# A first stage with bf16 mask products, fewer loads awaited at its opening, and second-attention scores that use a second PSUM bank for a tile's steps 1 and 3

### What does this kernel compute?

```python
# layer 1
q, k, v = split(x @ Wq + bq), split(x @ Wk + bk), split(x @ Wv + bv)
att = softmax(where(causal, q @ k.T / sqrt(16), -inf))
x = layernorm(x + layernorm(concat(att @ v) @ Wo + bo) * gamma + beta)
# layer 2
scale = maximum(mean(abs(weight)), 1e-5)
x = layernorm(x + x @ (clip(round(weight / scale), -1, 1) * scale).T)
# layer 3
q, k, v = heads(x @ Wq1.T), kv_heads(x @ Wkv.T)
q, k = rotary(q / norm(q)), rotary(k / norm(k))
att = softmax(where((cols <= rows) & (cols > rows - 128), q @ k.T / 4, -inf))
x = layernorm(x + concat(att @ v) @ Wproj.T)
# layer 4: attention of 8 heads of 128 whose values and outputs are gated sums over 8 experts
x = layernorm(x + routed(x))
```

### What was edited?

The mask is one 128 x 128 bf16 block instead of a float32r one of 128 x 384, and its product, with a bf16 identity, has 128 columns instead of 256. TensorE, ScalarE and VectorE wait at the opening for x and five loads (identity, wq, wk, bq, bk); the other fourteen are awaited where they are first used. The ternary weight is made at places 38 to 42 of the first sequence, from a weight that now lies in x3, and the sum for it goes through bank 4. The two large clears move from VectorE to GpSimd, and a third memset with them. In the first sequence, chunks 1 and 3 use xhl as their buffer, and the first pair is loaded at place -17 instead of -4. Steps 1 and 3 of a tile of the second attention put their scores in bank 7 instead of bank 6.

```diff
         ident = sb("ident", [P, P])
-        identr = sb("identr", [P, P], F32R)
-        cmask = sb("cmask", [P, 3 * P], F32R)
+        identb = sb("identb", [P, P], BF16)
+        cmask = sb("cmask", [P, P], BF16)
         tscale = sb("tscale", [P, 2])
...
         gates_out = sb("gates_out", [P, FH, 2, NT, E])
-        wt = pT[:, 0, 0:DK * D].rearrange("p (k n) -> p k n", k=DK)
-        ones = pT[:, 1, 0:P]
-        tri = pT[:, 2, 0:3 * P]
+        wt = x3[:, 0:DK, :]
+        ones = x3[:, DK, 0:P]
+        tri = gw[:, 0, 0:P]
...
+        first_loaded = sem("first_loaded")
         loaded = sem("loaded")
+        cleared = sem("cleared")
+        tern_ready = sem("tern_ready")
         const_v = sem("const_v")
...
-        LOADS = [(wq[:], dram["wq"]), (wk[:], dram["wk"]), (wv[:], dram["wv"]), (wo[:], dram["wo"]),
-                 (bq[:], dram["bq"]), (bk[:], dram["bk"]), (bv[:], dram["bv"].partition_broadcast(P)),
+        FIRST_LOADS = [(ident[:], dram["ident"]), (wq[:], dram["wq"]), (wk[:], dram["wk"]), (bq[:], dram["bq"]), (bk[:], dram["bk"])]
+        LOADS = [(wv[:], dram["wv"]), (bv[:], dram["bv"].partition_broadcast(P)), (wt, dram["wt"]), (wo[:], dram["wo"]),
                  (bo[:], dram["bo"].partition_broadcast(P)), (gamma[:], dram["gamma"].partition_broadcast(P)),
-                 (beta[:], dram["beta"].partition_broadcast(P)), (wt, dram["wt"]), (w1[:], dram["w1"]),
+                 (beta[:], dram["beta"].partition_broadcast(P)), (w1[:], dram["w1"]),
                  (wp[:], dram["wp"]), (wsel[:], dram["wsel"]), (cos[:], dram["cos"]), (sin[:], dram["sin"]),
                  (rank[:], dram["rank"].partition_broadcast(P)),
-                 (rscale[:], dram["route_scale"].partition_broadcast(P)), (ident[:], dram["ident"])]
+                 (rscale[:], dram["route_scale"].partition_broadcast(P))]
...
         LAST_AT = 329
+        SIDE_AT = (1, 3)
+        CLEAR_AT, SUM_AT, TERN_AT = 20, 38, 42
         GATE_PARTS = 19
...
             return STB[(7 * (g + 1) + (s if s < 3 else s + 1)) % 2]
+
+        def bank_of_step(k):
+
+            return WVB if k in SIDE_AT else SCB
...
+        def pieces(b, n):
+
+            return xhl[:, :, 0, :] if b == 0 and n % 2 else raw[:]
+
+        def stored(eng, b, n):
+
+            if b == 0 and n % 2:
+                eng.wait_ge(first_stored, 16 * (n // 2 + 1))
+            else:
+                eng.wait_ge(split_stored, 16 * (n // 2 + 1) if b == 0 else 16 * (4 * b - 2 + n + 1))
+
         @block.sync
...
             sp.dma_start(x_in[:], dram["x"][0].rearrange("(t p) d -> p t d", p=P)).then_inc(x_loaded, 16)
+            for dst, src in FIRST_LOADS:
+                sp.dma_start(dst, src).then_inc(first_loaded, 16)
             for dst, src in LOADS:
...
                         sp.dma_start(dram["qk"][which, :, c * P:(c + 1) * P, :].rearrange("a p t -> p a t"),
-                                     raw[:].bitcast(F32)).then_inc(split_stored, 16)
-                if 0 <= r + 4 < UNITS and (r + 4) % MAXIMA == 0:
-                    pair = (r + 4) // MAXIMA
+                                     pieces(b, n).bitcast(F32)).then_inc(first_stored if b == 0 and n % 2 else split_stored, 16)
+                soon = b == 0 and r == CHUNK_AT[1] + 3
+                if soon or 0 <= r + 4 < UNITS and (r + 4) % MAXIMA == 0 and (b or r > 0):
+                    pair = 0 if soon else (r + 4) // MAXIMA
                     g = b * PAIRS + pair
-                    sp.wait_ge(split_stored, 64 * b + (32 if pair < NT else 64))
+                    for n in range(2 if pair < NT else 4):
+                        stored(sp, b, n)
                     if g >= WINDOW:
...
                     else:
-                        sp.wait_ge(const_v, 16)
+                        sp.wait_ge(cleared, 3)
                     first = 2 * (g % WINDOW)
...
+            g_.memset(q4[:].bitcast(F32), 0.0).then_inc(cleared, 1)
+            g_.memset(k4[:].bitcast(F32), 0.0).then_inc(cleared, 1)
+            g_.memset(tri, 0.0).then_inc(const_p, 1)
             g_.memset(mhalf[:], -0.5).then_inc(const_p, 1)
             g_.memset(eps[:], LN_EPS).then_inc(const_p, 1)
-            g_.memset(tri, 0.0).then_inc(const_p, 1)
             g_.memset(zero[:], 0.0).then_inc(const_p, 1)
             pool.wait_ge(const_p, 4)
-            g_.affine_select(out=tri[:, P:2 * P], in_=tri[:, P:2 * P], compare_op=ALU.is_ge, fill=MASKED, base=0,
+            g_.affine_select(out=tri, in_=tri, compare_op=ALU.is_ge, fill=MASKED, base=0,
                              pattern=[[-1, P]], channel_multiplier=1).then_inc(const_g, 1)
-            all_loaded(pool)
+            pool.wait_ge(cleared, 2)
             pool.wait_ge(const_g, 1)
+            g_.memset(k4[MROW:MROW + 1].bitcast(F32), 1.0).then_inc(cleared, 1)
+            pool.wait_ge(cleared, 3)
...
                 if r == OUT_AT[0]:
+                    if b == 0:
+                        all_loaded(pool)
                     pool.wait_ge(res_loaded, 16 * b + 16)
...
             a = nc.scalar
-            all_loaded(act)
-            a.activation(identr[:], ident[:], ACT.Copy).then_inc(const_a, 1)
+            act.wait_ge(first_loaded, 16 * len(FIRST_LOADS))
+            a.activation(identb[:], ident[:], ACT.Copy).then_inc(const_a, 1)
             act.wait_ge(const_g, 1)
...
                         act.wait_ge(chunk_ps, 4 * b + n + 1)
-                        if 4 * b + n:
-                            act.wait_ge(split_stored, 16 * (4 * b + n))
-                        a.activation(raw[:, 0, :], ps[:, OTB, :], ACT.Identity,
+                        if b == 0 and n >= 2:
+                            stored(act, 0, n - 2)
+                        elif b:
+                            stored(act, *divmod(4 * b + n - 1, 4))
+                            if b == 1 and n == 0:
+                                stored(act, 0, 2)
+                        a.activation(pieces(b, n)[:, 0, :], ps[:, OTB, :], ACT.Identity,
                                      bias=(bk if which else bq)[:, c:c + 1]).then_inc(hi_ready, 1)
...
                             act.wait_ge(av1_ps, (e1 - RING1) // KV + 1)
-                        a.activation(p1T[:, e1 % RING1, :], ps[:, SCB, :], ACT.Exp, scale=ATT_SCALE).then_inc(exp1_ready, 1)
+                        a.activation(p1T[:, e1 % RING1, :], ps[:, bank_of_step(k), :], ACT.Exp, scale=ATT_SCALE).then_inc(exp1_ready, 1)
...
             v.memset(ones, 1.0).then_inc(const_v, 1)
-            v.memset(q4[:].bitcast(F32), 0.0).then_inc(const_v, 1)
-            v.memset(k4[:].bitcast(F32), 0.0).then_inc(const_v, 1)
-            dve.wait_ge(const_v, 6)
+            dve.wait_ge(const_v, 4)
             v.memset(vaug[:, :, :, HD:HD + 1], 1.0).then_inc(const_v, 1)
             v.memset(v1aug[:, :, :, HD:HD + 1], 1.0).then_inc(const_v, 1)
-            v.memset(k4[MROW:MROW + 1].bitcast(F32), 1.0).then_inc(const_v, 1)
-
-            all_loaded(dve)
+            dve.wait_ge(first_loaded, 16 * len(FIRST_LOADS))
             v.tensor_scalar(out=wq[:], in0=wq[:], scalar1=ATT_SCALE, scalar2=None, op0=ALU.mult).then_inc(scaled_w, 1)
             v.tensor_scalar(out=bq[:], in0=bq[:], scalar1=ATT_SCALE, scalar2=None, op0=ALU.mult).then_inc(scaled_w, 1)
-            v.tensor_reduce(out=tsum[:, 0:1], in_=wt.rearrange("p k n -> p (k n)"), axis=AX.X, op=ALU.add,
-                            apply_absolute_value=True).then_inc(const_v, 1)
-            dve.wait_ge(absum_ps, 1)
-            v.tensor_scalar(out=tscale[:, 1:2], in0=ps[:, 7, 0:1], scalar1=1.0 / (D * D), scalar2=LN_EPS,
-                            op0=ALU.mult, op1=ALU.max).then_inc(const_v, 1)
-            dve.wait_ge(const_v, 11)
-            v.tensor_scalar(out=tscale[:, 0:1], in0=tscale[:, 1:2], scalar1=0.5, scalar2=None, op0=ALU.mult).then_inc(const_v, 1)
-            v.tensor_scalar(out=tsum[:, 1:2], in0=tscale[:, 1:2], scalar1=-0.5, scalar2=None, op0=ALU.mult).then_inc(const_v, 1)
-            dve.wait_ge(const_v, 13)
-            v.tensor_scalar(out=tern[:], in0=wt, scalar1=tsum[:, 1:2], scalar2=None, op0=ALU.is_lt).then_inc(const_v, 1)
-            dve.wait_ge(const_v, 14)
-            v.scalar_tensor_tensor(out=tern[:], in0=wt, scalar=tscale[:, 0:1], in1=tern[:], op0=ALU.is_gt,
-                                   op1=ALU.subtract).then_inc(const_v, 1)
-            dve.wait_ge(const_v, 15)
-            dve.wait_ge(const_a, 2)
-            v.memset(pad[:], 0.0).then_inc(const_v, 1)
+
+            def ternary(b, r):
+                if b == 0 and r == CLEAR_AT:
+                    all_loaded(dve)
+                if b == 0 and r == SUM_AT:
+                    v.tensor_reduce(out=tsum[:, 0:1], in_=wt, axis=AX.XY, op=ALU.add,
+                                    apply_absolute_value=True).then_inc(tern_ready, 1)
+                if b == 0 and r == TERN_AT:
+                    dve.wait_ge(absum_ps, 1)
```

(42 more changed lines are left out.)

### What did one profiled run look like?

The page is one execution under the profiler, slowest core; times in us unless marked ns, Lnnn a source line. Parts: engine busy times, 40 slices in busy tenths (PEclk is TensorE's granted clock), DMA queues, the critical chain, the costliest instruction groups (busy, mean ns, idle before and its releaser), DMA issues. The chain is left out here.

```text
span 3296.2 us, 58442 instructions
## 1 busy us (share of the span) xinstructions
PE 3023.1 (92%) x15506; PEld 2343.6 (71%) x15506; DVE 2473.9 (75%) x6556; ACT 1582.6 (48%) x3806; POOL 1490.5 (45%) x2128
## 2 busy tenths in 40 slices
PE   5988989988876479999999999999999999999995
PEld 3555665656543268888888888888888888888884
DVE  4565676676553378888888888888888888888886
ACT  1456666667655234444444444444444444444444
POOL 0223343433332235555545545555555555555556
PEclk9999999999977589999999999999999999999998
DMA  3222212212100040111010110111010101011101
GB/s 96 87 70 70 69 54 80 78 54 68 45 23 23 26 174 25 38 55 38 25 67 26 38 56 37 38 54 38 25 63 29 38 25 67 25 38 54 38 36 66
DMA packets 61581, 169.71 MB, mean 51 GB/s; under 512 B 12432, under 2 KB 26128, under 8 KB 50704
## 3 DMA queue, kind: packets, MB, share of 16 engines
q1 hardware_dynamic: 61456, 168.28, 14.5%
HBM read 132.06 MB, written 35.65 MB: 51 GB/s over the span
## 5 line engine op out<-in xcount | busy, mean ns | idle before, releaser
L1553 PE MATMUL psB<-whl,cT 128*128 128x512 f32 x3120 | 777.0, 397 | 7.7 <-DVE vacc L1435 6.5
L1553 PE MATMUL psB<-whl,xhlB 128*128 128x512 f32 x3072 | 745.8, 392 | 0.3
L1553 PEld LDWEIGHTS psB<-whl,cT 128*128 128x128 f32 x3120 | 579.5, 188 | 146.2 <-DVE vacc L1435 10.3
L1553 PEld LDWEIGHTS psB<-whl,xhlB 128*128 128x128 f32 x3072 | 577.8, 188 | 128.4 <-DVE part L1431 1.7
L1363 ACT ACTIVATE weighted<-psB,go 128x256 f32<-128x256 f32 x1040 | 431.0, 470 | 384.7 <-PE psB L1553 379.4
L1317 POOL TENSOR_TENSOR total<-weighted 128x256 f32<-128x256 f32 x260 | 191.6, 737 | 854.5 <-ACT weighted L1363 820.4
L1435 DVE SCALAR_TENSOR_TENSOR vacc<-psB,gs,vacc 128x128 f32<-128x128 f32 x1536 | 435.5, 343 | 41.4 <-PE psB L1553 40.9
L723 DVE TENSOR_REDUCE nmx<-psA 128x1 f32<-128x128 f32 (+3 forms) x512 | 246.3, 485 | 286.7 <-PE psA L960 283.0
L1317 POOL TENSOR_TENSOR total<-total,weighted 128x256 f32<-128x256 f32 x520 | 400.8, 771 | 76.3 <-ACT weighted L1363 45.1
L1373 ACT ACTIVATE vhl<-vsum 128x128 fp32r<-128x128 f32 x256 | 79.6, 311 | 464.0 <-DVE vsum L1470 464.0
L548 ACT ACTIVATE pT<-psA 128x384 f32<-128x384 f32 (+1 forms) x384 | 199.7, 522 | 165.0 <-PE psA L983 135.0
(11 more groups left out here) (188 smaller groups left out, 5052.6 us busy)
## 6 DMA issues: line engine op xcount, KB each, us to landing
xhlB<-routed_input SPq DMA_DIRECT2D x65, 1024.0 KB, 4.8
stage<-in_wf SPq DMA_DIRECT2D x8, 2304.0 KB, 9.2
split_heads<-raw SPq DMA_DIRECT2D x32, 512.0 KB, 2.8
q<-split_heads SPq DMA_DIRECT2D x192, 64.0 KB, 2.2
k<-split_heads SPq DMA_DIRECT2D x192, 64.0 KB, 2.3
routed_input<-xhl SPq DMA_DIRECT2D x8, 1024.0 KB, 3.9
x_in<-in_x SPq DMA_DIRECT2D x8, 512.0 KB, 4.0
x<-in_x SPq DMA_DIRECT2D x8, 512.0 KB, 4.6
```

The costliest lines, as they stand in the source:

```text
L1553: last = mm(out, stationary(s), moving(m), start=(k == 0), stop=(k == n - 1))
```

### How fast was the old version?

| what | value |
|---|---|
| time, median of 3 runs | 3295.21 us (3288.07 to 3296.4) |
| the profiled execution: time, span | 3297.91 us, 3296.2 us |
| busy over the span: TensorE products, VectorE, ScalarE, GpSimd | 3023.1, 2473.9, 1582.6, 1490.5 us |
| TensorE busy from 240 to 360 us | 109.09 of 120 us |
| TensorE busy from 960 to 1080 us | 83.00 of 120 us, mean granted clock 0.77 |
| last of the 20 transfers of the opening issued | 11.27 us |
| first product of queries and keys of the row maxima | 45.13 us |
| mask products (identity by mask, 128 x 256) | 512, mean 289 ns of one, 148.2 us busy |

### Did it help?

The edit hardly moved the run time (-0.44%).

The change makes the kernel a little faster: 3281.09 us (3278.44 to 3282.48, 6 runs) against 3294.15 us (3288.07 to 3296.4, 6 runs), ratio 0.9956 with a 95% interval of 0.9945 to 0.9966. That is 13 us of the 45 forecast. A second measurement, in another job, gave 3277.96 against 3299.6 us, ratio 0.9936 (0.9922 to 0.9949), so 21.6 us.

What follows compares the result with a forecast made beforehand. TensorE was taken to bound the first stage up to about 900 us, with the second stage untouched. Opening 12, mask product 16 and scores 17 sum to 45 us, so 3250 us, 8 in 10 between 3222 and 3277.

Steps and rivals of the forecast that it cites:

- The opening, forecast as 12 us: Start of the kernel: with six awaited transfers instead of 20, transpositions begin near 7.5 us instead of 19.12; 12 us gained.
- The mask product, forecast as 16 us: First stage, 8 x 64 products of 0.12 us: half the columns save 0 to 31 us, taken as 16.
- The scores, forecast as 17 us: Second attention: score steps in a second bank lose 31 of 61.6 us of waits; after give-backs, 17 us gained.
- the normalisation of the tile before: Second attention, step 1 of the 24 later tiles: a new wait for this normalisation gives 7 us back.
- The tail, part of the same term: End of first stage, only the last sequence's second attention left: 0.69 us waits for exponentials at each score step, partly removed.

### Why was the prediction wrong?

**The outcome.** The forecast was 3250 us, 45 us below the kernel before, with a range from 3222 to 3277. It took 3281.1 us, so 13 us were gained (3294.2 to 3281.1), and 21.6 us in a second measurement. The direction was right, the size wrong by a factor of two to three. The main cause is that only the opening paid: alone it took 3274.8 us against 3295.5, a gain of 20.7 us. The two terms that were to come in each sequence, 33 of the 45 us, did not. The mask product, which was to add 16 us, took 7 us away (3281.95 us with opening and bf16 mask product). The second bank for the scores, which was to add 17 us, brought little or nothing (ratio to the kernel before 0.9962 without it, 0.9956 and 0.9936 with it).

The table sets two measures side by side: the gain in the median time against the kernel before in the same job, and the lead at the last unit, which is how much sooner the last unit of the row maxima begins in the profiled execution than in that of the kernel before (at 878.70 us).

| kernel | gain in time, us | lead at the last unit, us |
|---|---|---|
| opening alone | 20.7 | 15.6 |
| opening and bf16 mask product of 256 columns | 19.1 | 15.8 |
| opening and bf16 mask product of 128 columns | 13.6 | 13.5 |
| the full change, two measurements | 13.1 and 21.6 | 12.8 and 11.1 |
| the full change, first tiles in one bank | 21.2 | 18.6 |
| opening, no mask product | 41.4 | 36.1 |

Behind the last unit the profiled executions took 2404.9 to 2418.6 us, and two kernels that are alike there, the opening alone and the one with a bf16 mask product of 256 columns, took 2411.8 and 2418.6. So a difference of a few us in time is put down to a change in the units only as far as the lead shows it.

**The opening, forecast as 12 us: right in kind, too small.** The forecast had the last awaited transfer in by 7.3 us and the first transposition near 7.5; it came at 6.51 instead of 19.12, 12.6 us sooner. Another 5.6 us came behind it: the first unit of the row maxima began at 26.91 instead of 45.13, 18.2 us sooner. Of these, 3.6 are two projection chunks that took 1.95 us each where they had taken 3.75 before (three of the four chunks were slow before, one after), and 2.0 are a shorter wait for the load of the first pair (3.98 to 1.95 us), which no longer stands behind the third chunk. The slow chunks are slow by the clock, as the last section shows, and how many there are differs from one execution to the next; the lead at the first unit was 16.0 to 18.2 us. At the last unit 15.6 us of it were left with the opening alone. The rest of the 20.7 us, about 5, lies behind the last unit, and why is not shown.

**The mask product, forecast as 16 us: the step that failed.** The forecast took 0.12 us from its start to the next start as the price of its 256 columns, and said that half of the columns might leave 0.06, or all of the 0.12 if loading the next weights sets the step. It does. After the change the next product is recorded 0.04 us after the mask product, but lasts 0.36 instead of 0.28 us, and the second product behind it begins 0.44 us behind the unit (the product of queries and keys ahead of the mask product) in both kernels. Its weights start to load when the mask product starts and take the rest of the 0.12 us. The Trainium skill, page "TensorE: Matmul & The Clock Gate", section "LDWEIGHTS (loading the stationary operand)", puts a weight load at its columns over 1.2 in ns; for 128 columns that is an estimate of 107 ns, and the trace agrees where load and product are recorded apart, with 0.11 to 0.12 us from one start to the other. Fewer columns than the next load covers are not a saving. Only where narrow weights follow, the 8 columns of the transposed maxima once for each pair, does the narrower mask product save some 0.05 us (0.41 instead of 0.45 us from the unit to the second product behind it, at 64 of the 512 places). Over the long stretch in the middle the kernel with opening and bf16 mask product took 469.1 us and the one with the opening alone 469.5.

The second half of this step is that a saving on TensorE's stream arrives only in part. With the mask product left out, which saves the full 0.12 us at each place of this kind, a sequence took 116.1 instead of 119.3 us: 3.2 of 7.7 us. The kernel took 3254.1 us, 28 less than with the bf16 mask product, where 61 us of products were gone. A busy share of nine tenths had been read as "bound by TensorE", but at some places of each sequence TensorE waits for results of the other engines, and it then comes there sooner and waits longer: in the middle, from sequence 4 to the last unit, it was without a product for 59.7 us instead of 50.

**Where the mask product lost time.** Its narrower form left TensorE with fewer columns in the first two sequences, where the later layers do not yet fill the stream. The granted clock there, a mean of the levels 1.2 and 2.4 GHz, was 0.91 and 0.92 of full speed with 256 columns and 0.88 and 0.89 with 128, in each of the profiled executions, and the two sequences took 152.0 to 154.2 us instead of 149.4 to 150.6. Three profiled executions had 256 columns and four 128, and the two sets do not overlap. That the number of columns does it, and not bf16, is shown by a bf16 mask product of 256 columns: 0.91 and 150.6 us, and a lead of 15.8 us at the last unit, where the opening alone has 15.6 and 128 columns 13.5. So 2 of the 7 us are traced to this; the profiled execution was 5.1 us longer than that of the opening alone, 3.1 of it behind the last unit, and the rest of the 7 us stays open.

**The scores, forecast as 17 us: the gain was right, the give-backs were missed.** The waits at the score products fell from 61.6 to 28.1 us, 33.5 less, where the forecast had 31. (It took all 61.6 us as waits for exponentials, and the row gives 58.1 to them; half of that is 29.) It counted 7 us back for the normalisation of the tile before, where the profile shows 10.5 us of waits, which the 28.1 hold, and 7 more, unnamed, for other waits. This last is the step that failed: the other waits took 32.1 us. First, TensorE's transpositions of the normalised rows x1 to x3 wait 33.1 us instead of 13.4. These rows come out of a chain of VectorE, GpSimd and ScalarE that no score product hurries, so TensorE comes there sooner and waits longer. Second, bank 7 also takes late transpositions of the sequence before (its attention outputs), and two of them stand in the same places as steps 1 and 3 of a first tile. Each now waits for an exponential just begun: 12.4 us in all that were not there before, and 0.98 and 1.23 us of the lead at these places in each sequence. With these two steps left in their old bank the 12.4 us were gone (2.5 us of waits instead of 14.9), the middle stretch took 466.4 us instead of 473.3, and the kernel took 3274.4 us, 7.6 below the same kernel with one bank for all steps, with a lead at the last unit of 18.6 us against 13.5. So the second bank is worth some 5 us up to the last unit if the first tiles keep out of it, and the full change, with 12.8 and 11.1 us of lead there, gives all of that away. How much of it the final time shows stays open, as the two measurements of the full change differ (0.9956 and 0.9936, against 0.9938 with the first tiles in one bank). That the chain behind the normalised rows is the reason for the first give-back is read from the waits; no kernel with a faster chain was run.

**The tail, part of the same term: open.** The forecast took the waits of 0.69 us in the last sequence's tiles as a plain gain. The last tiles took 69.0 us before at a granted clock of 0.72, and 71.9 at 0.57 and 68.2 at 0.65 in two executions of the change, 62.7 at 0.80 with the first tile in one bank. Two kernels without the second bank had 72.1 us at 0.64 and 68.2 at 0.78, so the clock's differences are not shown to be an effect of the change. At nearly the same clock (0.80 and 0.78) the tiles with the second bank took 5.5 us less, 62.7 against 68.2, and behind the last unit the three kinds of waits fell from 47.1 to 38.9 us, where they rose from 22.5 to 28.4 in the middle. So the tail is where the second bank did gain, but one execution of each kernel cannot tell how much.

### What carries over to other kernels?

Before narrowing a product, look at the weight load of the product behind it: if the distance between two starts is that load, fewer columns are not a saving, and in a stretch where the engine isn't full they may cost clock. Before moving a product to another PSUM bank in a list that interleaves several stages, write down for each place who else takes that bank there; the wait turns up at the other user's instruction and not at the one that was moved. And when a program has several changes in it, price the one at the opening by the first marker behind it, and follow the lead from there: what is gained or lost later shows at the place where the lead changes, free of the scatter of the stages behind it.

### What did the runs show of the hardware?

A product's recorded start can lie inside its own weight load: behind the short mask product the next one is recorded at 518.54, its load runs from 518.50 to 518.70, and its duration grows by the same 0.08 us. Behind a bf16 mask product of 256 columns the next product is recorded 0.04 us later just the same, and lasts 0.36 us. Starts alone would have shown a saving of 0.08 us at nearly each of the 512 places that is not there. The bf16 weight load lasts 0.10 us against 0.19 in float32r, and this stayed without an effect that shows: from sequence 4 to the last unit the kernels took 469.1 and 469.4 us with a bf16 mask product and 469.5 with a float32r one.

In the opening, chunk products of the same form took 3.75 us and later 1.95. The profile shows a granted clock of 1.00 there, but the record of the granted clock has no entry before 37.9 us in the kernel before and 14.8 us after, and this first entry is full speed. The last slow chunk ended at 37.5 and 14.1 us, just ahead of it. In the kernel with opening and bf16 mask product the entry stands at 13.8 us, within the first chunk, which then took 3.34 us (10.97 to 14.31); with the opening alone it stands at 18.9, within the second, which took 3.34 too (16.11 to 19.45). Products that take twice as long ahead of the first entry were at the lower of the two levels, 1.2 GHz, by these figures, and the 1.00 in front of it is not a measurement. The rise came at 13.8 to 19.8 us in the seven profiled executions with the new opening, all of which began their transpositions at 6.5 to 7.1 us. So it moves by 6 us at the same start, and it decides whether one chunk or two are slow, and with it whether the first unit begins near 27 or near 29 us.
